# One core, attention and mixing stages: values matmuls in two column halves, mean group behind the next tile's last ffW1 group, reciprocals moved, last product on GpSimd

**Trace summary.** How to read it: one execution, slowest core, us unless ns; L and a number is a source line. 1 busy time by engine, 2 the same in 40 slices (tenths; PEclk the granted TensorE clock), 3 DMA queues, 4 the chain that set the end, 5 groups by cost and what they waited for, 6 DMA issues and landing times. The chain is left out here.

```text
span 2638.2 us, 36389 instructions
## 1 busy us (share of the span) xinstructions
PE 2416.5 (92%) x13046; PEld 1439.8 (55%) x13046; DVE 1665.0 (63%) x3268; ACT 1470.6 (56%) x1905; POOL 221.2 (8%) x316
## 2 busy tenths in 40 slices
PE   7898989999999999999999999888879999999998
PEld 4557743333333333333333333655658888888886
DVE  3555587888888888888888884666542343323432
ACT  3434307667667667667667678555643444434442
POOL 5220000110010110010110012000000000000000
PEclk9999959999999999999999999988989999999999
DMA  4558840111001111011111001211150000000000
GB/s 168 204 213 307 317 170 5 56 53 54 26 35 56 56 53 54 26 35 56 56 53 54 27 34 48 83 59 48 40 188 4 25 24 24 8 16 24 24 16 8
DMA packets 80327, 185.22 MB, mean 70 GB/s; under 512 B 11506, under 2 KB 31474, under 8 KB 73458
## 3 DMA queue, kind: packets, MB, share of 16 engines
q1 hardware_dynamic: 80180, 183.32, 19.9%
HBM read 106.72 MB, written 76.04 MB: 69 GB/s over the span
## 5 line engine op out<-in xcount | busy, mean ns | idle before, releaser
L1472 ACT ACTIVATE probs<-ps 128x1024 f32<-128x1024 f32 (+3 forms) x960 | 847.6, 936 | 336.3 <-PE ps L1141 336.0
L1806 DVE TENSOR_REDUCE cmax<-ps 128x1 f32<-128x512 f32 (+4 forms) x1408 | 726.9, 569 | 139.6 <-PE ps L1104 135.4
L1104 PE MATMUL ps<-k_stack,q_stack 64*128 64x512 f32 (+4 forms) x1920 | 618.4, 449 | 90.6 <-DVE cmax L1803 66.2
L1104 PEld LDWEIGHTS ps<-k_stack,q_stack 64*128 64x128 f32 x1920 | 285.5, 188 | 614.1 <-DVE cmax L1806 397.7
L1161 PE MATMUL ps<-probs,v_aug 128*32 128x512 f32 (+3 forms) x3840 | 471.1, 563 | 0.1
L1803 DVE CUSTOM_DVE_ANT_0 masked<-ps,mask_qk 128x512 bf16<-128x512 f32 x512 | 332.7, 688 | 70.0 <-PE ps L1104 69.4
L1141 PE MATMUL ps<-q_stack,k_stack 64*128 64x512 f32 (+2 forms) x1920 | 327.6, 393 | 14.5 <-ACT neg_row L1462 8.1
L1278 PE MATMUL ps<-a_hi,ffw_rest 128*128 128x512 f32 x640 | 252.0, 394 | 0.3 <-PEq L1305 0.3
L1278 PE MATMUL ps<-a_lo,ffw_rest 128*128 128x512 f32 x640 | 249.1, 389 | 0.0
L1624 ACT ACTIVATE full<-ps,cols 128x512 f32<-128x512 f32 x128 | 88.1, 688 | 281.9 <-PE ps L1278 281.9
L1141 PEld LDWEIGHTS ps<-q_stack,k_stack 64*128 64x128 f32 x1920 | 187.8, 186 | 80.0 <-ACT probs L1472 39.9
(11 more groups left out here) (219 smaller groups left out, 2671.3 us busy)
## 6 DMA issues: line engine op xcount, KB each, us to landing
k_stack<-k_hi SPq DMA_DIRECT2D x32, 544.0 KB
ffw_in<-ffw SPq DMA_DIRECT2D x8, 1408.0 KB, 8.7
ffw_hi<-ffw_hi_st SPq DMA_DIRECT2D x8, 1408.0 KB, 4.8
ffw_lo<-ffw_lo_st SPq DMA_DIRECT2D x8, 1408.0 KB, 5.7
k_stack<-k_lo SPq DMA_DIRECT2D x16, 544.0 KB
v_in<-v_rows SPq DMA_DIRECT2D x16, 544.0 KB, 7.1
q_stack<-q_hi SPq DMA_DIRECT2D x32, 256.0 KB
ffw_rest<-ffw_hi SPq DMA_DIRECT2D x2, 4096.0 KB, 19.2
```

What stands on the lines that cost most here:

```text
L1104: nc.tensor.matmul(chunk_ps[(ti, m)][:, 0:w], q_stack[par][rows, hl // 2, q0:q0 + P], k_stack[par][rows, hl // 2, first:first + w], start= ...
L1472: nc.scalar.activation(probs[:, n % NP_SLOTS, :, first:TILE], score_ps(b, pair)[:, :, first:TILE], ACT.Exp, scale=SCALE).then_inc(exp_done, 1)
L1806: nc.vector.tensor_reduce(dst, chunk, AX.X, ALU.max).then_inc(max_taken, 1)
```

**Old kernel.**

- time, median of 3 runs: 2642.24 us (2640.12 to 2643.33)
- profiled execution, its own time: 2639.88 us
- its span: 2638.2 us
- TensorE matmul busy: 2416.5 us, 92%
- VectorE busy: 1665.0 us, 63%
- ScalarE busy: 1470.6 us, 56%
- GpSimd busy: 221.2 us, 8%
- VectorE row maxima, unmasked (L1806): 726.9 us busy, 139.6 us idle before them, 135.4 of it for TensorE
- values matmuls (L1161), 3840 recorded: 471.1 us busy

**Reference program.**

```python
# attention part, 16 heads of 16, N = 16 + 1024 + 1024 tokens, causal
scores = jnp.einsum('bhnd,bhmd->bhnm', q, k) / jnp.sqrt(jnp.float32(dh))
scores = jnp.where(causal, scores, jnp.float32(-1000000000.0))
attn = jax.nn.softmax(scores, axis=-1)
o = jnp.einsum('bhnm,bhmd->bhnd', attn, v).transpose(0, 2, 1, 3).reshape(Bb, N, D)
# what is called the mixing stage here
y = o @ Wo.T
y = jax.nn.gelu(y @ ffW1.T + ffb1) @ ffW2.T + ffb2
out = y[:, NPERSIST + Tt:, :]
newQ = (out @ Wqkv.T)[..., :D]
return out * _mem_read(newQ, pf)
# around both parts
x = _layernorm(x + attention_part(x))
x = _layernorm(x + ffn_part(x))
```

**Patch.** In the attention, `values` issues the matmuls of a full-width block (all but the first block of a half) in two parts of 256 query columns, and the maxima of the third place go between the two parts. The first block and the narrower diagonal blocks keep one part, with the maxima behind it. In the mixing stage the "mean" group moves behind the next tile's last ffW1 group. The sums of the softmax get a semaphore of their own and are loaded as soon as the product of the tile before is done; their reciprocals move: two pieces follow the two "o" groups, one follows ffW1 group 1 and one group 5. The product of deviation and reciprocal deviation (x1) moves from VectorE to GpSimd.

```diff
--- before.py
+++ after.py
@@ -118,7 +118,7 @@
     for i in range(NT):
         out += [("o", i, 0)] + ([("var", i - 1, 0)] if i else []) + [("o", i, 1)]
         out += hidden(i + 1, 0, 1) + [("z", i, 0)] + hidden(i + 1, 2, 3, 4)
-        out += [("r", i, m) for m in range(KD)] + hidden(i + 1, 5, 6) + [("mean", i, 0)] + hidden(i + 1, 7)
+        out += [("r", i, m) for m in range(KD)] + hidden(i + 1, 5, 6, 7) + [("mean", i, 0)]
     return out + [("var", NT - 1, 0)]
 
 
@@ -531,7 +531,7 @@
         any_step = sem("any_step")
         any_ready, any_sum, general_ready = sem("any_ready"), sem("any_sum"), sem("general_ready")
         mix_w_loaded, mix_w_hi, mix_w_lo = sem("mix_w_loaded"), sem("mix_w_hi"), sem("mix_w_lo")
-        ol_loaded, xin_loaded, o_step, o_hi, o_lo = sem("ol_loaded"), sem("xin_loaded"), sem("o_step"), sem("o_hi"), sem("o_lo")
+        o_loaded, l_loaded, xin_loaded, o_step, o_hi, o_lo = sem("o_loaded"), sem("l_loaded"), sem("xin_loaded"), sem("o_step"), sem("o_hi"), sem("o_lo")
         mix_ready, mix_act, mix_dve, mix_hi = sem("mix_ready"), sem("mix_act"), sem("mix_dve"), sem("mix_hi")
         r_done, res_done, dev_done, sq_done = sem("r_done"), sem("res_done"), sem("dev_done"), sem("sq_done")
         l_inverted = sem("l_inverted")
@@ -732,13 +732,17 @@
                 return t[bass.ds(i, 1)].rearrange("o p m n -> (o p) m n")
 
             def load_o(i):
-                for dst, src in ((o_in, o_tiles), (l_in, l_tiles)):
-                    sp.dma_start(dst, tile(src, i)).then_inc(ol_loaded, 16)
+                sp.dma_start(o_in, tile(o_tiles, i)).then_inc(o_loaded, 16)
+
+            def load_l(i):
+                sp.dma_start(l_in, tile(l_tiles, i)).then_inc(l_loaded, 16)
 
             def load_x(i):
                 sp.dma_start(x_in, tile(x_tiles, i)).then_inc(xin_loaded, 16)
 
             def next_o(i):
+                sp.wait_ge(o_step, i)
+                load_l(i)
                 sp.wait_ge(o_lo, i)
                 load_o(i)
 
@@ -747,6 +751,7 @@
 
                     sp.wait_ge(mix_w_lo, 5)
                     sp.wait_ge(o_stored[0], 16 + 16 * N_O * (UNITS - 1))
+                    load_l(0)
                     load_o(0)
                     load_x(0)
                 else:
@@ -920,13 +925,26 @@
 
             def normalise_o(i):
                 pool.wait_ge(l_inverted, L_PIECES * (i + 1))
+                pool.wait_ge(o_loaded, 16 * (i + 1))
                 nc.gpsimd.tensor_tensor(o_in, o_in, l_in, ALU.mult).then_inc(o_step, 1)
 
             clear(UNITS - 1, [0])
             normalise_o(0)
             clear(UNITS - 1, [1])
-            with pool.Fori(1, NT) as i:
-                normalise_o(i)
+
+            def normalise_x(i):
+                pool.wait_ge(rstd_done, i + 1)
+                pool.wait_ge(x1_stored, 16 * (i + 1))
+                for m in range(KD):
+                    nc.gpsimd.tensor_tensor(x1[:, m, :], dev[:, m, :], rstd[:, :], ALU.mult).then_inc(x1_done, 1)
+
+            normalise_o(1)
+            for i in range(NT):
+                if i:
+                    normalise_x(i - 1)
+                if i + 2 < NT:
+                    normalise_o(i + 2)
+            normalise_x(NT - 1)
 
 
         @block.tensor
@@ -1142,7 +1160,7 @@
                                           q_stack[par][rows, pair, q0 + at:q0 + TILE], start=True, stop=True)
                 mm.then_inc(score_ready, 1)
 
-            def values(u, par, b):
+            def values(u, par, b, between):
 
                 ti, s = BLOCK_LIST[b]
                 k, first, diagonal = EXP_BLOCKS[ti][s]
@@ -1156,11 +1174,18 @@
                     pe.wait_ge(exp_done, EXP_UNIT * u + 2 * b + 2)
                 if s == 0:
                     pe.wait_ge(o_copied, HALVES * u + ti + 1)
-                for hl in range(GROUP):
-                    p_t = probs[:, (2 * b + hl // PAIR) % NP_SLOTS, hl % PAIR, first:TILE]
-                    mm = nc.tensor.matmul(po_ps[VW * hl:VW * (hl + 1), first:TILE], v_aug[par][:, k, VW * hl:VW * (hl + 1)], p_t,
-                                          start=s == 0, stop=s == len(EXP_BLOCKS[ti]) - 1)
+
+                cuts = [0, FAST, TILE] if s and first == 0 else [first, TILE]
+                for n, (at, upto) in enumerate(zip(cuts, cuts[1:])):
+                    if n:
+                        between()
+                    for hl in range(GROUP):
+                        p_t = probs[:, (2 * b + hl // PAIR) % NP_SLOTS, hl % PAIR, at:upto]
+                        mm = nc.tensor.matmul(po_ps[VW * hl:VW * (hl + 1), at:upto], v_aug[par][:, k, VW * hl:VW * (hl + 1)], p_t,
+                                              start=s == 0, stop=s == len(EXP_BLOCKS[ti]) - 1)
                 mm.then_inc(pv_done, 1)
+                if len(cuts) == 2:
+                    between()
 
             def unit(u, v, par, last):
 
@@ -1189,8 +1214,7 @@
                             slot_free(u, SLOT_OF[("scores", x, pair)], last)
                             scores(u + after, par ^ after, x, pair)
                         maxima(b, pair)
-                    values(u, par, b)
-                    maxima(b, 2)
+                    values(u, par, b, lambda: maxima(b, 2))
 
             pe.sem_inc(negT_ready, 1)
             pe.sem_inc(pv_done, NP_SLOTS // 2)
@@ -1831,7 +1855,7 @@
             def invert_sums(i, n):
 
                 at = slice(n % 2 * SUB, (n % 2 + 1) * SUB)
-                dve.wait_ge(ol_loaded, 32 * (i + 1))
+                dve.wait_ge(l_loaded, 16 * (i + 1))
                 nc.vector.reciprocal(l_in[:, n // 2, at], l_in[:, n // 2, at]).then_inc(l_inverted, 1)
 
             def cut_o(i):
@@ -1850,13 +1874,9 @@
 
             def invert_std(i):
                 dve.wait_ge(mix_act, i + 1)
+                if i:
+                    dve.wait_ge(x1_done, KD * i)
                 nc.vector.reciprocal(rstd[:, :], std[:, :]).then_inc(rstd_done, 1)
-
-            def normalise(i):
-                dve.wait_ge(x1_stored, 16 * (i + 1))
-                dve.wait_ge(rstd_done, i + 1)
-                for m in range(KD):
-                    nc.vector.tensor_tensor(x1[:, m, :], dev[:, m, :], rstd[:, :], ALU.mult).then_inc(x1_done, 1)
 
             def cut_x1(i, src=x1_in[:, :, :]):
                 dve.wait_ge(x1_hi, i + 1)
@@ -1869,14 +1889,16 @@
             for kind, i, m in MIX:
                 if kind == "f":
                     mix_low(kind, i, m, [t[:, m, :] for t in g_p], full[(i * KF + m) % len(full)])
-                    if i + 1 < NT and 2 <= m < 2 + L_PIECES:
-                        invert_sums(i + 1, m - 2)
+                    if i == 0 and 2 <= m < 2 + L_PIECES:
+                        invert_sums(1, m - 2)
+                    if 0 < i < NT - 1 and m in (1, 5):
+                        invert_sums(i + 1, 2 + m // 4)
                     if m == KF - 1 and i + 1 < NT:
                         cut_o(i + 1)
                 elif kind == "o":
                     mix_low(kind, i, m, [t[:, m, :] for t in out_p], out_sb[:, m, :])
-                    if i and m == KD - 1:
-                        normalise(i - 1)
+                    if i + 2 < NT:
+                        invert_sums(i + 2, m)
                 elif kind == "z":
                     mix_low(kind, i, m, [t[:, 0, :] for t in hz_p], z_full)
                 elif kind == "r":
@@ -1904,7 +1926,6 @@
                         cut_x1(0, o_in)
                 else:
                     invert_std(i)
-            normalise(NT - 1)
 
 
             def gated_psum(i, name):
```

**Predicted.** It took mutual waits of TensorE and VectorE to bound the attention, and TensorE's wait for the residual sum to cost the mixing stage; 53 us plus 28 and 4 us made 85 us less: 2557 us, range 2510 to 2615 us.

**Effect.** The edit saved 1.5% of the run time.

The changed kernel takes 2601.03 us (median; 2600.33 to 2601.42) against 2641.18 us before on the same chip: ratio 0.9846, 95% interval 0.9834 to 0.9858, so 40 us or 1.5% less. The time lies in the stated range of 2510 to 2615 us, but 85 us less had been forecast.

What follows compares the result with a forecast made beforehand.

Steps and rivals of the forecast that it cites:

- The attention's mechanism: Attention: TensorE and VectorE wait for each other by turns; third-place chunks between the values' halves give VectorE work 0.5 us sooner.
- The term for the attention: Attention: splitting the values takes 0.15 us net off each of 352 split blocks, 53 us less.
- this net figure: Attention: 0.15 us net a split block, from roughly 0.4 to 0.5 us of mutual wait.
- a price of at most 0.22 us: Attention: two 256-column values groups show 1.28 us against 1.06 for the whole, up to 0.22 us more.
- a mutual wait of 0.4 to 0.5 us: Attention: TensorE and VectorE lose roughly 0.4 to 0.5 us a block waiting for each other.
- The mixing term: Mixing stage: 43.7 us of wait less about 16 gives 28 us gained, plus an estimated 4 us.
- The step on the reciprocals: Mixing stage: three 1.74 us reciprocals ahead of the residual sum on VectorE leave that place, shortening TensorE's 43.7 us wait.
- The step that the mean group behind one more ffW1 group would cover the rest: Mixing stage: one more ffW1 group ahead of the mean covers what the moved reciprocals leave of TensorE's 43.7 us wait.
- that wait (some 16 us): Mixing stage: some 2 us a tile, about 16 us, comes back before the variance group, as work still precedes the deviations.
- 4 us in all: Mixing stage: an estimated 4 us gained from x1 leaving VectorE and from fewer gaps.

**Why the direction was right and the size wrong.**

The kernel became 40 us faster, 2641 to 2601 us, where 85 us had been forecast. The main cause of the gain is in the mixing stage: the reciprocals of the softmax sums no longer stand ahead of the residual sum on VectorE. A kernel with the attention part of the change and, of the mixing part, only the moved reciprocals and the earlier load of the sums that they need takes 2587.7 us. Its mixing stage is 267.6 us long where the kernel before has 302.8: 35 us. The move of the mean group in the same change gives 12 us of this back (280.0 us against 268.0 without it). The attention part earns 17 us (2623.1 us when it is the only change, against 2640.3).

**The attention's mechanism was right.** The prediction said that TensorE and VectorE wait for each other by turns, because a values group holds the next chunks back, and that chunks between two halves break this. With the split alone and the chunks left behind it the kernel gained nothing (2619.5 us against 2616.1 without the split), so the earlier hand-over is what earns the 17 us. The visible wait for the maxima fell from 73.1 to 7.2 us. That VectorE's reads hold TensorE was shown by reading only half the columns of most of the wide chunks (512 columns), with whole values: the attention fell from 1213.9 to 1113.0 us.

**The term for the attention was mis-sized: 53 us forecast, 17 us measured.** It took 0.15 us net for each of 352 split blocks; the measured 17.8 us are 0.05 us. The step that failed is this net figure, made of a price of at most 0.22 us and a mutual wait of 0.4 to 0.5 us that the split was to remove. The gross recovery was there: the pair of chunks ahead of the values fell from 0.89 to 0.33 us (medians over 240 us of trace). Two things ate most of it, both missed.

- The price is not that of halving. Two halves back to back take 1.00 us like the whole group. It is that of changing from one kind of matmul to the other: values use 128 rows and 32 output columns a tile and float32 operands, chunks and scores 64 rows, 128 columns and float32r operands. With chunks between them the halves take 0.57 us each, 0.14 us more in all; the pair between them 0.10 us more than behind whole values; and the scores behind a half 0.11 us more than behind a pair. That is 0.35 us a block, where the prediction had put at most 0.22. The Trainium skill (TensorEngine Tiling (Array Packing), Key Properties) says that a change of the tiling mode drains TensorE. The trace agrees, in that the halves cost more only with the other kind between them (1.00 us without, 1.14 with). That a drain is the cause no run here isolates, nor whether the shape or the number format counts: they change together.
- A part of the wait only moved. The pair between the halves takes 0.71 us, and 0.44 us when VectorE's reads are light, so 0.27 us of it is the wait for VectorE. The chunks rotate through three banks. Two are given just ahead of the first half, and the second chunk of the next pair needs the bank of the first of these, which VectorE is still reading.

In a block with wide chunks these sum to a loss by the medians: 0.35 + 0.27 less the 0.56 us recovered is 0.06 us more. The gain comes from the blocks whose pair ahead of the next values is narrow. There the pair used to wait for VectorE's reading of the wide chunks before it, 1.18 us for 272 columns, 0.95 us for 256 and 0.84 us for 16, and now takes 0.22, 0.21 and 0.10 us. The traces of both kernels bear this out block by block, from the start of a block's values to the start of the next ones, as the mean of 14 units: the 9 split blocks of a unit with a narrow pair became 1.63 us shorter together, and the 13 with a wide one 0.46 us longer, though single ones of these lie between 0.43 us shorter and 0.68 us longer. That leaves 1.2 us a unit, 19 us in 16 units. No run splits the narrow blocks alone.

**The mixing term was 32 us forecast, 23 us measured, with one step of the wrong sign.** The sum let all 43.7 us of the wait ahead of the mean go for some 16 us ahead of the variance group, 28 us, and added 4 us. The step on the reciprocals held: three of 1.74 us stood ahead of the residual sum, and with them moved the wait ahead of the mean fell from 43.7 us in total to 18.8, even with the mean group at its old place. The step that the mean group behind one more ffW1 group would cover the rest failed. It cut that wait to 12.2 us, 6.6 less, not to nothing, and brought 14.0 us of a new wait ahead of the variance group. The forecast had seen that wait (some 16 us), but not that it came from the very move that it credited. Both waits together fell by 17.5 us, not 28. The timeline of the changed kernel shows the order that makes it:

```profile
1772.42 1.98 PE L1249 MATMUL ps<-res,mean_w 128*128 128x512 f32 x4 [1.44 <-DVE res L1912]
...
1774.55 3.43 DVE L1873 TENSOR_TENSOR q_stack<-v_aug,q_stack 128x512 fp32r<-128x512 f32 x2
1774.71 2.72 POOL L929 TENSOR_TENSOR mix_in<-mix_in 128x1024 f32<-128x1024 f32 x1 [17.16 <-DVE mix_in L1859]
...
1777.46 1.05 ACT L1516 CAST k_stack<-mix_in 128x1024 fp32r<-128x1024 f32 x1 [5.00 <-POOL mix_in L929]
...
1778.55 1.23 DVE L1863 TENSOR_TENSOR k_stack<-mix_in,k_stack 128x1024 fp32r<-128x1024 f32 x1 [0.57 <-ACT k_stack L1516]
...
1779.69 1.28 DVE L1922 TENSOR_TENSOR dev<-res,ps 128x512 f32<-128x512 f32 x2
1781.00 1.15 ACT L1615 ACTIVATE sq<-dev 128x512 f32<-128x512 f32 x2 [2.49 <-DVE dev L1922]
...
1782.21 2.51 PE L1249 MATMUL ps<-sq,mean_w 128*128 128x512 f32 x4 [2.32 <-ACT sq L1615]
```

TensorE is through with the mean's matmuls at 1773.84, when its ffW2 group starts, but the deviations start on VectorE at 1779.69. In VectorE's fixed order they now stand behind the last ffW1 group's subtraction and the cut of the next tile, and that cut waits for GpSimd's product of the sums and ScalarE's cast. TensorE runs out of ffW2 work and waits 2.32 us. With the mean group ahead the deviations stand ahead of both:

```profile
1763.65 2.63 PE L1249 MATMUL ps<-res,mean_w 128*128 128x512 f32 x4 [2.31 <-DVE res L1912]
...
1766.32 1.28 DVE L1922 TENSOR_TENSOR dev<-res,ps 128x512 f32<-128x512 f32 x2
```

They start 2.7 us after the mean, and the variance group waits for nothing.

**The product on GpSimd earned nothing.** The forecast gave 4 us in all to it and to fewer gaps. Back on VectorE the kernel took 2587.7 us, with it on GpSimd 2587.7 us.

**The gaps cost more than their length.** In the same stage the busy time of TensorE changes with the same 928 matmuls. The columns are window, its length, busy us of PE, PEld, DVE, ACT and POOL, granted clock, DMA share, GB/s; before, changed, and changed with the mean group ahead:

```profile
1646.50:1949.30 302.80, 249.85 (x928) 183.72 (x928) 177.46 (x193) 174.02 (x271) 18.77 (x7) 0.90 0.18 61
```

```profile
1630.90:1910.90 280.00, 243.80 (x928) 179.37 (x928) 183.19 (x179) 174.69 (x271) 36.72 (x21) 0.93 0.19 64
```

```profile
1629.30:1897.30 268.00, 237.89 (x928) 176.28 (x928) 175.08 (x179) 174.99 (x271) 36.68 (x21) 0.96 0.19 66
```

Of the 22.8 us, 16.8 are idle time (52.95 to 36.20 us) and 6.0 are busy time, with the mean granted clock up from 0.90 to 0.93. Of the 12.0 us that the mean's move costs, 6.1 are idle time and 5.9 are busy time (0.96 to 0.93). The clock falls behind a gap. In the kernel before, TensorE was busy for 0.84 of the 7 us ahead of 1803 us, with a wait of 6.45 us; the 6 us behind it were granted 0.51, almost wholly the lower of the two levels, 1.2 GHz:

```profile
1796.00:1803.00 7.00, 0.84 (x4) 0.37 (x2) 6.97 (x9) 2.51 (x5) 0.00 (x0) 0.94 0.00 0
1803.00:1809.00 6.00, 5.71 (x10) 3.19 (x11) 4.33 (x6) 0.00 (x0) 2.68 (x1) 0.51 0.34 87
```

In the changed kernel the 5 us behind the wait of 2.32 us for the squares were granted 0.66:

```profile
1774.00:1782.00 8.00, 5.89 (x25) 4.33 (x24) 6.40 (x6) 2.05 (x3) 2.72 (x1) 1.00 0.47 149
1782.00:1787.00 5.00, 4.79 (x10) 3.01 (x11) 3.66 (x3) 4.90 (x8) 0.00 (x0) 0.66 0.16 60
```

The forecast had 4 us in all for this and for the product; the busy time alone gave 6.0.

**What to carry to other kernels.**

Find what stands ahead of the operand that the busiest engine waits for in each engine's fixed order: moving three 1.74 us reciprocals that nobody needed yet, with the load that they need, was worth 35 us over 8 tiles. Before moving a group later to cover one wait, follow what it feeds: here the result's reader fell behind a cut that waits for two other engines, and the covered 6.6 us came back as 14.0 us elsewhere and a lower clock. Splitting a matmul group to slip others between is not priced by the halves but by the changes from one kind of matmul to the other around them, and with few banks the wait moves to the pair slipped in unless the reader also gets faster.

**What the runs showed of the hardware.**

Changing between float32 matmuls of 128 rows by 32 columns and float32r matmuls of 64 rows by 128 columns cost about 0.17 us each time, by the difference that follows; no run changes the shape or the number format alone. A block with whole values changes twice, ahead of the values and behind them; a split block does so four times. The values, the pair behind or between them and the scores take 1.00 + 0.34 + 0.46 = 1.80 us in the first, and 0.57 + 0.44 + 0.57 + 0.57 = 2.15 us in the second where VectorE holds nothing: 0.35 us for two changes more.

A VectorE subtraction of two SBUF operands, 0.69 us at the median, took 2.85 to 2.89 us once in each of seven tiles of the changed kernel's mixing stage, as in the two at 1774.55 that together span 3.43 us while GpSimd's product runs from 1774.71 for 2.72 us: the second starts at 1775.09, beside that product, and ends at 1777.98, behind it. The Trainium skill (SBUF — State Buffer, Who interferes with whom) says that a VectorE instruction with two SBUF inputs contends with a GpSimd instruction that reads SBUF, and that the loser waits for the whole instruction; these rows agree. It held nothing up in this tile, as the cut behind it waited for ScalarE's cast until 1778.51. The product of deviation and reciprocal deviation, 512 columns, takes 1.29 us on GpSimd and 0.68 us on VectorE, and neither place made the kernel faster.
